# Patch transform moved ahead of the input convolution, on pairs of tiles, in a four-layer fp32 kernel on Trainium2

**Trace summary.** One profiled execution on the slowest core, in us unless ns is written; L12 is line 12 of the kernel. 1 busy time (PEld: TensorE's weight loads), 2 busy tenths in 40 slices (PEclk: granted clock), 3 DMA queues, 4 the chain that ended last, 5 costly groups with the idle time before them and its releaser, 6 DMA issues. The chain is left out here.

```text
span 25505.5 us, 440196 instructions
## 1 busy us (share of the span) xinstructions
PE 23815.7 (93%) x147480; PEld 16191.6 (63%) x147480; DVE 15811.9 (62%) x23975; ACT 7039.7 (28%) x13096; POOL 10957.5 (43%) x8564
## 2 busy tenths in 40 slices
PE   6998998989999999899999988999999889998999
PEld 5775555667765556577655565777555647676767
DVE  4445555556668874566688845665888556666643
ACT  2333332123333321233333301333333112222222
POOL 0000000046656640366566602665666118787820
PEclk9999998899999998999999979999999799999999
DMA  3220001444432224444322234443222246666643
GB/s 81 57 62 26 20 21 43 115 100 102 99 76 80 79 69 110 105 102 100 80 80 78 75 94 111 101 102 84 79 79 80 82 116 136 136 142 133 140 92 73
DMA packets 875645, 2256.60 MB, mean 88 GB/s; under 512 B 257480, under 2 KB 509132, under 8 KB 762800
## 3 DMA queue, kind: packets, MB, share of 16 engines
q1 hardware_dynamic: 454512, 1309.67, 22.8%
q0 software_dynamic: 419840, 928.94, 14.4%
HBM read 1860.59 MB, written 385.13 MB: 88 GB/s over the span
## 5 line engine op out<-in xcount | busy, mean ns | idle before, releaser
L1706 POOL DMA_INDIRECT e_got<-table,e_idx x6144 | 7892.7, 1285 | 4230.8 <-issue 1766.9
L1722 POOL DMA_INDIRECT e_got<-table,e_idx x2048 | 2776.9, 1356 | 706.8 <-issue 492.6
L1114 DVE SCALAR_TENSOR_TENSOR b_acc<-b_z,b_dwc,b_acc 112x1024 f32<-112x1024 f32 x2112 | 2617.4, 1276 | 4.2
L285 PE MATMUL d_p<-d_xs,d_ws 125*96 125x512 f32 x9216 | 2480.7, 414 | 80.8 <-issue 57.2
L516 PE MATMUL a_p_qk<-a_wst,a_stack 125*128 125x192 f32 x12288 | 2424.1, 333 | 26.1 <-DMA a_stack<-in_xp 8.4
L1043 ACT ACTIVATE b_ys<-b_p_in 128x304 f32<-128x304 f32 x2112 | 893.8, 423 | 5223.8 <-PE b_p_in L975 5223.7
L943 PE MATMUL b_p_conv<-b_z,b_diag_a 64*64 64x512 f32 x19008 | 2277.7, 599 | 1.5 <-DVE b_g_a L1129 1.5
L1760 DVE TENSOR_TENSOR e_got<-e_got,e_wt 128x1536 f32<-128x1536 f32 x1024 | 1772.5, 1747 | 693.2 <-DMA e_got<-table,e_idx 690.2
L1100 DVE TENSOR_TENSOR b_ym<-b_p_f,b_mask 128x304 f32<-128x304 f32 x2112 | 1001.3, 474 | 1796.3 <-PE b_p_f L918 1785.8
L516 PEld LDWEIGHTS a_p_qk<-a_wst,a_stack 125*128 125x128 f32 x12288 | 2012.1, 190 | 123.8 <-ACT a_qh L638 80.2
L925 PEld LDWEIGHTS b_p_z<-const,b_ym 128*66 128x66 f32 (+2 forms) x12672 | 1649.3, 171 | 429.4 <-issue 32.9
(11 more groups left out here) (274 smaller groups left out, 40024.3 us busy)
## 6 DMA issues: line engine op xcount, KB each, us to landing
e_got<-table,e_idx POOLq DMA_INDIRECT x8192
a_stack<-in_xp SPq DMA_DIRECT2D x256, 387.0 KB
c_stack<-planes SPq DMA_DIRECT2D x256, 387.0 KB
d_stack<-planes SPq DMA_DIRECT2D x256, 387.0 KB
table<-i_acc SPq DMA_DIRECT2D x256, 384.0 KB, 2.3
b_x<-planes SPq DMA_DIRECT2D x132, 395.1 KB
b_xr<-planes SPq DMA_DIRECT2D x264, 197.5 KB
planes<-b_out SPq DMA_DIRECT2D x264, 197.5 KB
```

Source lines behind the costliest of these rows:

```text
L285: mm = pe.matmul(out, ws[i][:, dx, lo:hi], xs[j][:, r0:r0 + QROWS, dx:dx + W], start=(dx == i == j == 0), stop=False)
L1114: dve.scalar_tensor_tensor(out=a, in0=rows, scalar=dwc[0:M[D], D, k:k + 1], in1=a, op0=ALU.mult, op1=ALU.add).then_inc(chain, 1)
L1706: pool.indirect_dma_start(out=self.got[q][:, t, c * REC:(c + 1) * REC], out_offset=None, in_=self.flat, in_offset=bass.IndirectOffsetOnAxi ...
L1722: pool.indirect_dma_start(out=self.got[q][:, t, c * REC:(c + 1) * REC], out_offset=None, in_=self.flat, in_offset=bass.IndirectOffsetOnAxi ...
```

**Old kernel.**

| | us |
|---|---|
| median of 3 runs (lowest, highest) | 25524.35 (25506.17, 25534.23) |
| the profiled execution, its span | 25507.03, 25505.5 |
| TensorE busy (matmul) | 23815.7 (93%) |
| VectorE busy | 15811.9 (62%) |
| GpSimd busy | 10957.5 (43%) |
| ScalarE busy | 7039.7 (28%) |
| L975, input convolution, busy | 1632.2 |
| L918, transform, busy | 1466.5 |

**Task.**

```python
def _L1_conv_ref(x, w_in, w_dw, fft_mask, w_out):     # C2 = 288, P = 8, HIDDEN = 144
    y = jnp.einsum('oc,bchw->bohw', w_in, x)          # 48 -> 288 planes
    yp = y.reshape(B, C2, ht, P, wt, P).transpose(0, 1, 2, 4, 3, 5)
    f = jnp.fft.rfft2(yp) * fft_mask[None]            # 8x8 patches
    yp = jnp.fft.irfft2(f, s=(P, P))
    y = yp.transpose(0, 1, 2, 4, 3, 5).reshape(B, C2, H2, W2)
    y = lax.conv_general_dilated(y, w_dw, ..., feature_group_count=C2)   # 3x3, padding 1
    x1, x2 = jnp.split(y, 2, axis=1)
    return jnp.einsum('oc,bchw->bohw', w_out, jax.nn.gelu(x1, approximate=False) * x2)
...
x = x + _L1_conv_ref(_gn(x), ...)
```

**Patch.** The transform and the widening change places. The 49 planes of two neighbouring tiles lie on partitions 0 to 48 and 64 to 112: x is loaded twice, the second time shifted by 16 pixels, and `xt` holds eight pairs. For each pair, `turned` puts the pixels onto the partitions (128 columns) and ScalarE copies the result to `xp`; `spectrum` applies the patch transform to both tiles at once (128 columns) and ScalarE copies that to `xf`; `widen` then multiplies each tile's spectra by w, rows 0 to 63 of the array for the first tile into one bank and rows 64 to 127 for the second into another (304 columns each). VectorE multiplies both banks by the mask, into four buffers in place of two. The two banks also hold, in columns 304 to 431, the results of `turned` and `spectrum`.

```diff
--- before.py
+++ after.py
...
-        xt = [sb(f"xt{i}", [WIDE, NT, 128]) for i in range(2)]
-        x, xr, out = sb("x", [CP, SROWS, WP]), sb("xr", [128, 2, QROWS, WP]), sb("out", [128, 2, QROWS, WP])
-        win, w = sb("win", [CP, NC]), sb("w", [WIDE, NC])
+        xt = [sb(f"xt{i}", [128, NH, 128]) for i in range(2)]
+        xp = [sb(f"xp{i}", [128, 128]) for i in range(2)]
+        xf = [sb(f"xf{i}", [128, 128]) for i in range(2)]
+        x, xr, out = sb("x", [PAIR, SROWS, WP]), sb("xr", [128, 2, QROWS, WP]), sb("out", [128, 2, QROWS, WP])
+        win, w = sb("win", [CP, NC]), sb("w", [128, NC])
...
-        ys = [sb(f"ys{i}", [128, NC]) for i in range(2)]
-        ym = [sb(f"ym{i}", [128, NC]) for i in range(2)]
+        ym = [sb(f"ym{i}", [128, NC]) for i in range(4)]
...
-        p_in, p_f, p_y = pb("p_in"), pb("p_f"), pb("p_y")
+        p_in, p_y = [pb("p_in0"), pb("p_in1")], pb("p_y")
...
-                    sp.dma_start(x[:], planes(src, b, 0, CP, s * SROWS + 1, SROWS)).then_inc(x_loaded, 16)
+                    sp.dma_start(x[0:CP, :, :], planes(src, b, 0, CP, s * SROWS + 1, SROWS)).then_inc(x_loaded, 16)
+                    sp.dma_start(x[64:PAIR, :, :], shifted(src, b, 0, CP, s * SROWS + 1, 16)).then_inc(x_loaded, 16)
...
-                    pe.wait_ge(w_ready, b + 1)
+                    pe.wait_ge(w_ready, 2 * (b + 1))
+                    turned(n0, 0, 0)
+                    spectrum(n0, 0)
+                    turned(n0, 0, 1)
+
+                def turned(n, i, k):
+                    if k == 0:
+                        pe.wait_ge(xt_ready, n + 1)
+                    pe.wait_ge(masked, n * NT + 2 * (k - 1))
+                    pe.wait_ge(t_copied, n * NH + k)
+                    pe.matmul(p_in[0][:, FROM:FROM + 128], xt[i][:, k, :], env.c("ident"), start=True, stop=True).then_inc(t_ready, 1)
 
                 def spectrum(n, k):
-                    pe.wait_ge(in_copied, n * NT + (k + 1))
-                    pe.wait_ge(masked, n * NT + k)
-                    pe.matmul(p_f[:, 0:NC], env.c("dft"), ys[k % 2][:], start=True, stop=True).then_inc(f_ready, 1)
+                    pe.wait_ge(t_copied, n * NH + (k + 1))
+                    pe.wait_ge(masked, n * NT + 2 * k)
+                    pe.wait_ge(f_copied, n * NH + k)
+                    pe.matmul(p_in[1][:, FROM:FROM + 128], xp[k % 2][:], env.c("dft"), start=True, stop=True).then_inc(f_ready, 1)
+
+                def widen(n, k, more):
+                    pe.wait_ge(t_copied, n * NH + (k + 2 if more or k + 2 < NH else NH))
+                    pe.wait_ge(f_copied, n * NH + (k + 1))
+                    pe.wait_ge(masked, n * NT + 2 * k)
+                    for h in range(2):
+                        pe.matmul(p_in[h][:, 0:NC], xf[k % 2][64 * h:64 * h + 64, :], w[64 * h:64 * h + 64, :],
+                                  start=True, stop=True).then_inc(in_ready, 1)
 
                 def inverse(n, k, beats):
                     pe.wait_ge(masked, n * NT + (k + 1))
                     if k % 4 == 0:
                         pe.wait_ge(z_copied, n * 12 + 3 * (k // 4))
                     for g in range(3):
-                        mm = pe.matmul(p_z[g][0:MZ[g], k % 4 * 128:k % 4 * 128 + 128], ym[k % 2][:, LO[g]:LO[g] + MZ[g]],
+                        mm = pe.matmul(p_z[g][0:MZ[g], k % 4 * 128:k % 4 * 128 + 128], ym[k % 4][:, LO[g]:LO[g] + MZ[g]],
...
-                        if front:
-
-                            if t == 0:
-                                pe.wait_ge(xt_ready, n + 1)
-                            pe.wait_ge(in_copied, n * NT + t)
-                            pe.matmul(p_in[:, 0:NC], xt[par][:, t, :], w[:], start=True, stop=True).then_inc(in_ready, 1)
-                        if front and t >= 1:
-                            spectrum(n, t - 1)
-                        if mid and t == 0:
-                            spectrum(m, NT - 1)
+                        if front and t % 2 == 0:
+                            widen(n, t // 2, more)
                         if front and t >= 2:
                             inverse(n, t - 2, (1 if t in CONV else 2) if half else 0)
                         if mid and t < 2:
                             inverse(m, NT - 2 + t, (1 if t in CONV else 2) if half else 0)
+                        if front and t % 2:
+                            if t + 3 < NT:
+                                turned(n, par, t // 2 + 2)
+                            elif more:
+                                turned(n + 1, 1 - par, (t - 13) // 2)
+                            if t + 1 < NT:
+                                spectrum(n, t // 2 + 1)
+                            elif more:
+                                spectrum(n + 1, 0)
...
-                    act.wait_ge(x_loaded, (n - 1) * 16)
-                    act.wait_ge(in_ready, (n - 1) * NT)
-                    act.activation(xt[i][0:CP].rearrange("p t (y x) -> p t y x", x=16),
-                                   x[:, :, 1:1 + W].rearrange("p y (t x) -> p t y x", x=16), ACT.Copy).then_inc(xt_ready, 1)
+                    act.wait_ge(x_loaded, (n - 1) * 32)
+                    act.wait_ge(t_ready, (n - 1) * NH)
+                    act.activation(xt[i][0:PAIR].rearrange("p t (y x) -> p t y x", x=16),
+                                   x[:, :, 1:1 + W].rearrange("p y (t g x) -> p t g y x", g=2, x=16)[:, :, 0], ACT.Copy).then_inc(xt_ready, 1)
+
+                def copy_turned(n, k):
+                    act.wait_ge(t_ready, n * NH + (k + 1))
+                    act.wait_ge(f_ready, n * NH + (k - 1))
+                    act.activation(xp[k % 2][:], p_in[0][:, FROM:FROM + 128], ACT.Copy).then_inc(t_copied, 1)
+
+                def copy_spectrum(n, k):
+                    act.wait_ge(f_ready, n * NH + (k + 1))
+                    act.wait_ge(in_ready, n * NT + 2 * (k - 1))
+                    act.activation(xf[k % 2][:], p_in[1][:, FROM:FROM + 128], ACT.Copy).then_inc(f_copied, 1)
...
-                        if front:
-                            act.wait_ge(in_ready, n * NT + (t + 1))
-                            act.wait_ge(f_ready, n * NT + (t - 1))
-                            act.activation(ys[t % 2][:], p_in[:, 0:NC], ACT.Copy).then_inc(in_copied, 1)
+                        if front and t % 2:
+                            if t + 3 < NT or more:
+                                copy_turned(n + (t + 3) // NT, (t // 2 + 2) % NH)
+                            if t + 1 < NT or more:
+                                copy_spectrum(n + (t + 1) // NT, (t // 2 + 1) % NH)
...
-                    dve.tensor_copy(w[0:CP, :], p_y[0:CP, 0:NC]).then_inc(w_ready, 1)
+                    for r in (0, 64):
+                        dve.tensor_copy(w[r:r + CP, :], p_y[0:CP, 0:NC]).then_inc(w_ready, 1)
 
                 def weigh(n, k):
-                    dve.wait_ge(f_ready, n * NT + (k + 1))
-                    dve.wait_ge(inv_ready, n * NT + (k - 1))
-                    dve.tensor_tensor(ym[k % 2][:], p_f[:, 0:NC], mask[:], ALU.mult).then_inc(masked, 1)
+                    dve.wait_ge(in_ready, n * NT + (k + 1))
+                    dve.wait_ge(inv_ready, n * NT + (k - 3))
+                    dve.tensor_tensor(ym[k % 4][:], p_in[k % 2][:, 0:NC], mask[:], ALU.mult).then_inc(masked, 1)
...
-                        if front and t >= 1:
-                            weigh(n, t - 1)
-                        if mid and t == 0:
-                            weigh(m, NT - 1)
+                        if front and t % 2 == 0:
+                            weigh(n, t)
+                            weigh(n, t + 1)
...
```

More of the change, by code:

```diff
@@ L747, in layer1 @@
     LINKS = 18
+    NH = NT // 2
+    FROM = NC
     CONV = {3: (0, 0, 3), 4: (0, 3, 5), 5: (0, 5, 7), 6: (0, 7, 9), 8: (1, 0, 3), 9: (1, 3, 5), 10: (1, 5, 7), 11: (1, 7, 9),
@@ L780, in layer1 @@
         (weights_loaded, zeroed, diag_ready, mask_mm, mask_ready, fold_ready, folded, w_ready,
-         x_loaded, xt_ready, xr_loaded, in_ready, in_copied, f_ready, masked, inv_ready, z_copied,
+         x_loaded, xt_ready, xr_loaded, t_ready, t_copied, f_ready, f_copied, in_ready, masked, inv_ready, z_copied,
          zrow_ready, conv_ready, chain, gelu_ready, mul_ready, y_ready, res_ready,
@@ L784, in layer1 @@
              "weights_loaded", "zeroed", "diag_ready", "mask_mm", "mask_ready", "fold_ready", "folded",
-             "w_ready", "x_loaded", "xt_ready", "xr_loaded", "in_ready", "in_copied", "f_ready", "masked",
+             "w_ready", "x_loaded", "xt_ready", "xr_loaded", "t_ready", "t_copied", "f_ready", "f_copied", "in_ready", "masked",
              "inv_ready", "z_copied", "zrow_ready", "conv_ready", "chain",
@@ L855, in boxes_next @@
                             boxes.load_x(sp, U + u + 1, k)
+                sp.wait_ge(zeroed, 13 * b + 1)
+                sp.sem_inc(turn, 1)
                 load(0)
@@ L862, in _ @@
                 boxes_next(0, 0, True)
-                sp.wait_ge(zeroed, 12 * (b + 1))
```

(24 more changed lines are left out.)

**Predicted.** TensorE was taken to set the second layer's pace, with VectorE and GpSimd becoming the floor in the three images with gathers. Savings of 370 and 760 us sum to 1,130 us: 24,390 us, 8 in 10 between 24,170 and 24,690.

**After the run.** Faster: a run takes 3.6% less time than it did.

The changed kernel takes 24,607.69 us (median of 4 runs, 24,594.05 to 24,627.34) against 25,515.26 us (4 runs) for the kernel before: ratio 0.9644, 95% interval 0.9628 to 0.9661. The profiled execution has a span of 24,608.9 us, 896.6 us less than before. The forecast was 24,390 us with a range up to 24,690, so the time lies inside the range, 218 us above the forecast. One execution further down, the profiled one of experiment 3, took 43,850 us at a mean granted clock of 0.54 where its other four had 0.95; that experiment's ratio leaves it out.

What follows compares the result with a forecast made beforehand.

Steps and rivals of the forecast that it cites:

- the two halves of the rows overlap: Second layer, widening matmuls: the two 304-column matmuls on row halves run together and cost some 0.77 us a pair.
- the case without overlap: Second layer: if the row halves don't overlap, a strip saves 7.2 us at most; time some 24,700 us.
- TensorE's saving per strip: Second layer: convolution and transform go from 23.4 us a strip to 10.6 us, 12.8 us less.
- 370 us for the image: First image, no gathers: about 51 us a strip with some new waits, 11.3 us less over 33 strips.
- VectorE and GpSimd become the floor of the strips with gathers: Other three images: both at 53 us a strip, TensorE at 51; 56 us taken with hand-overs, 760 us less.
- The ways to slower: Second layer: copy, transform, copy, mask loop makes TensorE wait over 2 us a pair; about 25,800 us; slower 0.04.
- The second load of x: Second layer: the added load falls on DMA that is 0.30 busy; no time was added for it.

Runs made afterwards that it cites:

- experiment 3: The kernel before, with its 304-column input convolution done twice into the same bank (2,112 matmuls added, no value changed): 26,628.69 us, ratio 1.0429.

**Why the prediction was right, and which of its terms were not.**

**Main cause, shown.** In this layer TensorE works back to back, and the change takes 1.1 us of TensorE's time from each pair of tiles, from 2.26 to 1.18 us by the distances between starts. In the first image TensorE was busy 1869 of 1900 us before and 1657 of 1700 us after, and the layer's four passes took 932 us less in sum; the whole kernel went from 25,515 to 24,608 us (the forecast was 24,390). That TensorE's time is what sets the end was shown by adding to it: a 128-column matmul more per pair cost 204 us (0.19 us each), and the 304-column convolution done twice in the kernel before cost 1,107 us (0.52 us each).

**That the two halves of the rows overlap** was forecast, and is right. Two full-row matmuls with zero-padded weights in their place cost 303 us, 0.29 us a pair. The saving is less than the 0.51 us of a matmul, since the overlapping pair holds 0.72 us and not 0.51: some 0.2 us go with the change of rows, half at the pair's start and half at the return to full rows. The forecast for the case without overlap, about 24,700 us, was too mild: that kernel took 24,911 us.

**The size of TensorE's saving per strip was the term that was mis-sized.** The prediction took 12.8 us a strip, from busy times: 0.77 and 0.70 us a tile removed, 0.28, 0.28 and 0.77 us a pair added. Busy time of a short matmul counts the tail in which the next one already runs. From start to start the removed two hold 1.13 us where the taps precede them, not 1.47, and the added ones 1.18 us a pair, not 1.33. That makes 8*1.08 = 8.6 us a strip. Over the whole first image the two removed lines held 605 us and the three new ones hold 330, 8.3 us a strip less, since a convolution that did not follow the quadrant taps held only 0.51 us and not 0.61. Of these 275 us, 17 went back in the neighbouring matmuls, some of which now stand beside half rows or taps (an inverse transform held 0.80 us behind the half rows and 0.75 behind full rows), and 14 in more idle time of TensorE, half of it at the ends of the loop's turns. What was left is the 244 us of that image, 7.4 us a strip; the prediction had 11.3 us a strip after waits, 370 us for the image.

**That VectorE and GpSimd become the floor of the strips with gathers was wrong.** The prediction set them at 53 us a strip each and took 56 us in all. The saving came near, 687 us for the three images against 760, but for another reason: TensorE still nearly fills the strip by itself, 483 of 500 us. Leaving out a tap of VectorE's chain, 2.55 us a strip, took 28 us off the kernel and not 250; moving another tap to ScalarE took 18 us, no measurable difference. GpSimd waited for TensorE's pace for 91 of 500 us. TensorE isn't quite the only limit there: with full-row matmuls in place of the halves the pass of the first image took 0.35 us a pair more, and these three only 0.25 us. What VectorE does cost is small: TensorE waits 2.1 us a strip for its mask products where the gathers are, and these passes saved 6.9 us a strip against 7.4 without gathers. The two errors, a TensorE saving that was too large and a floor that wasn't there, partly cancelled, and that 760 us came so near 687 is luck. The forecast sum was 1,130 us, the measured one 908.

**The ways to slower did not come.** The prediction feared that the loop of copy, transform, copy and mask through two shared banks would stall TensorE by 2 us a pair, 16 us a strip; TensorE waited 2.1 us a strip for mask products. The code issues each step a pair ahead, which is the likely reason and was not tested. The second load of x cost nothing: without it the kernel took 24,639 us.

**What neither the prediction nor the change touched** was worth as much as a quarter of the gain. At each end of a turn of the strip loop TensorE stops for about 3 us, until a 16 KB block of instructions has landed and 1.7 to 2.0 us more have gone, and then runs at 1.2 GHz for some microseconds. With 14 strips a turn instead of 2 the changed kernel took 24,361 us and the kernel before 25,243 us (246 and 274 us less).

**What to carry to other kernels.**

Price a matmul by the distance from its start to the next one's start, read from the timeline, and not by its busy time: for short ones the two differ by nearly a factor of two (0.39 us busy, 0.22 us apart). When a product's output is several times wider than its input, do a linear transform that commutes with it on the narrow side; here that, with two tiles to a transform, gave 611 us without the halves of the rows. Before calling another engine the next floor because it is 90% busy, take a little work from it and see whether the time moves. Look at the ends of a loop's turns for stops that no semaphore explains; a longer body took 246 us off this kernel.

**What the runs showed of the hardware that I had not expected.**

- Two overlapping 64-row matmuls of 304 columns held TensorE 0.72 us, where one full-row matmul holds 0.51: 0.1 us more before the pair's second records start and 0.1 us more before the full-row matmul behind it starts.
- The end of a turn of a long loop cost TensorE 4.5 to 5.7 us in all: a stop of 2.4 to 3.8 us that no semaphore explains, and then a stretch at 1.2 GHz. In all 52 stops of the changed kernel a 16 KB block of instructions landed during the stop, and the next matmul started 1.7 to 2.0 us after it had landed. Straight code of 28 strips took in such blocks too, 36 in 500 us, with TensorE busy 500.0 of 500 us.
- VectorE at 478 of 500 us busy did not limit: with 1.5 us a strip taken from it the time was 24,379 against 24,361 us.
